# A Fourier stage folded about the middle of each part, with mirror images by matmul, and cross-attention with its query pieces spread over the slots

### Which function is being tuned?

```python
def _L0_attn_ref(x, Wq, bq, Wk, bk, Wv, bv, Wo, bo):   # D=256, H=16, dk=16, S=1024
    Q, K, V = proj(Wq, bq), proj(Wk, bk), proj(Wv, bv)
    qf = jnp.fft.rfft(Q, axis=-2)
    kf = jnp.fft.rfft(K, axis=-2)
    corr = jnp.fft.irfft(qf * jnp.conj(kf), n=S, axis=-2)
    w = lax.top_k(corr.transpose(0, 1, 3, 2), S)[0].transpose(0, 1, 3, 2)
    w = jax.nn.softmax(w, axis=-2)
    out = jnp.einsum('bhti,bhij->bhtj', w, V[:, :, :dk, :])
    return out.transpose(0, 2, 1, 3).reshape(B, S, D) @ Wo + bo

def _L0_xattn_ref(x, encoder_output, Wq, bq, Wkv, bkv, Wo, bo):   # 16 heads of 16
    ...
    att = jax.nn.softmax(jnp.einsum('bhtd,bhid->bhti', q, k) * (1.0 / np.sqrt(D)), axis=-1)
    y = jnp.einsum('bhti,bhid->bhtd', att, v)
    ...

x = _layernorm(x + _L0_attn_ref(x, ...), axis=-1)
x = _layernorm(x + _L0_xattn_ref(x, ctx_1024, ...), axis=-1)
x = _layernorm(x + _L0_ffn_ref(x, ...), axis=-1)
```

### What does the change do?

In the first stage each folded part is split once more, into the sum and the difference of itself and its mirror image about its middle. Cosines then need only the sum and sines only the difference, so each table has half the rows. The mirror image crosses partitions and is made by TensorE, by a matmul with a reversed identity (`turn_back`); `folding` is now followed by `folding_back`, which runs on VectorE after the first chunk of the cross spectrum. In the inverse transform cosine and sine parts are computed apart for half the lags, and VectorE adds and subtracts them for both halves. One operand is copied out of PSUM by ScalarE first. Loops over batch elements are unrolled. The wait for the inverse tables moves behind the first element's forward transform and projections. In cross-attention a query projection now covers two tiles in place of four; even slots have a transpose piece ahead of the turned weights and a projection behind them, and odd slots one projection.

```diff
--- before.py
+++ after.py
...
+    fold, fwd_odd = t["kblk_mem"], t["vblk_mem"][:, 0:KT, :]
     even = sb("even", [P, 4, D])
     fwd_even = sb("fwd_even", [P, 4, 256])
-    inv_odd = sb("inv_odd", [P, 4, 512])
-    inv_even = sb("inv_even", [P, 4, 256])
+    inv_odd = sb("inv_odd", [P, 4, 256])
+    inv_even = sb("inv_even", [P, 5, P + 1])
+    halves = sb("halves", [P, 4, D])
+    quarters = sb("quarters", [P, 2, 2, D])
+    z_even = sb("z_even", [P, KT, 256])
...
+    split = prod[:, :, :].rearrange("p (h c) n -> p h c n", h=2)
...
+            for b in range(B):
+                pool.wait_ge(halved, 3 * (b + 1))
+                pool.tensor_tensor(X[:, b * TPB:(b + 1) * TPB, :], X[:, b * TPB:(b + 1) * TPB, :],
                                    bo[:, :].unsqueeze(1).broadcast_to([P, TPB, D]), ALU.add).then_inc(bo_added, 1)
             pool.wait_ge(spectrum, 4 * B)
             pool.memset(ones_row[:, :], 1.0).then_inc(zeroed, 1)
-            pool.memset(fwd_odd[:, :, 0:HP * VW], 0.0).then_inc(zeroed, 1)
+            pool.memset(v_mem, 0.0).then_inc(zeroed, 1)
         @block.tensor
         def _(pe):
+            def turn_back(b):
+                pe.wait_ge(halved, 3 * b + 1)
+                for n in range(2):
+                    mm = pe.matmul(ps[0][:, n * D:(n + 1) * D], mirror, halves[:, 3 - n, :], start=True, stop=True)
+                mm.then_inc(mirrored, 1)
+                pe.wait_ge(halved, 3 * b + 3)
+                for n in range(2):
+                    mm = pe.matmul(ps[1][:, n * D:(n + 1) * D], mirror, quarters[:, n, 1, :], start=True, stop=True)
+                mm.then_inc(mirrored, 1)
             def forward(b):
-                pe.wait_ge(folded, b + 1)
+                pe.wait_ge(folded, 2 * b + 1)
                 for c in range(KT):
-                    for k in range(4):
-                        mm = pe.matmul(ps[c][:, :], fold[:, k, c * P:(c + 1) * P], fwd_odd[:, k, :],
-                                       start=(k == 0), stop=(k == 3))
+                    cs = slice(c * P, (c + 1) * P)
+                    for r in range(2):
+                        for k in range(2):
+                            mm = pe.matmul(ps[c][:, r * 256:(r + 1) * 256], fold[:, 2 * r + k, cs],
+                                           fwd_odd[:, k, r * 256:(r + 1) * 256], start=(k == 0), stop=(k == 1))
                     mm.then_inc(spectrum, 1)
+                    if c == 0:
+                        pe.wait_ge(folded, 2 * b + 2)
                     for h in range(2):
-                        for k in range(2):
-                            mm = pe.matmul(ps[2 + c][:, h * 256:(h + 1) * 256],
-                                           fold[:, 4 + 2 * h + k, c * P:(c + 1) * P], fwd_even[:, 2 * h + k, :],
-                                           start=(k == 0), stop=(k == 1))
+                        for r in range(2):
+                            mm = pe.matmul(ps[2 + c][:, (2 * h + r) * P:(2 * h + r + 1) * P], fold[:, 4 + 2 * r + h, cs],
+                                           fwd_even[:, h, r * P:(r + 1) * P], start=True, stop=True)
                     mm.then_inc(spectrum, 1)
             def batch(b, last):
@@ -738,16 +771,19 @@
                         mm.then_inc(v_done, 1)
                 for i, f in enumerate(SEQ):
                     r, q = f // 4, f % 4
-                    if i < 4 and i % 2 == 0:
-                        pe.wait_ge(corr_done, 2 + KT * b - 1 + i // 2)
+                    bank = ps[BANKS[i % 4]]
+                    if i in (0, 2):
+                        need(pe, parted, 2 * b - 1 + i // 2 if b else 0)
                     elif i >= 4:
                         pe.wait_ge(qk_copied, 8 * b + i - 3)
                     for k in range(KT):
-                        mm = pe.matmul(ps[4 + i % 4][:, :], xfT[:, k, r, q * P:(q + 1) * P], w_qk[:, k, :],
+                        mm = pe.matmul(bank[:, :], xfT[:, k, r, q * P:(q + 1) * P], w_qk[:, k, :],
                                        start=(k == 0), stop=(k == KT - 1 and f != 3))
                     if f == 3:
-                        mm = pe.matmul(ps[4 + i % 4][:, :], f0[:, :], b_qk[:, :], start=False, stop=True)
+                        mm = pe.matmul(bank[:, :], f0[:, :], b_qk[:, :], start=False, stop=True)
                     mm.then_inc(qk_done, 1)
+                    if i == 5 and not last:
+                        turn_back(b + 1)
                 if last:
                     pe.wait_ge(vblk_done, KT)
                     pe.wait_ge(v_copied, KT)
@@ -758,29 +794,36 @@
                 else:
                     forward(b + 1)
-                pe.wait_ge(cross_done, 1 + 3 * b + 1)
+                if b == 0:
+                    pe.wait_ge(inv_in, 32)
+                pe.wait_ge(cross_done, 3 * b + 1)
                 for c in range(KT):
                     cs = slice(c * P, (c + 1) * P)
-                    pe.wait_ge(qk_copied, 8 * b + 6 + 2 * c)
+                    even = ps[BANKS[c]]
+                    pe.wait_ge(qk_copied, 8 * b + 5 + c)
+                    pe.matmul(even[:, 0:P - 1], cross[:, 7, cs], inv_even[:, 1, 0:P - 1], start=True, stop=True)
+                    pe.matmul(even[:, P - 1:256], cross[:, 3, cs], inv_even[:, 0, :], start=True, stop=False)
+                    pe.matmul(even[:, P - 1:256], cross[0:1, 7, cs], inv_even[0:1, 4, :], start=False, stop=True)
                     for h in range(2):
-                        for n in range(2):
-                            mm = pe.matmul(ps[5 + 2 * c][:, h * 256:(h + 1) * 256], cross[:, 2 + h + 4 * n, cs],
-                                           inv_even[:, 2 * h + n, :], start=(n == 0), stop=(n == 1))
+                        mm = pe.matmul(even[:, 256 + h * P:256 + (h + 1) * P], cross[:, 2 + 4 * h, cs], inv_even[:, 2 + h, 0:P],
+                                       start=True, stop=True)
                     mm.then_inc(inv_even_done, 1)
-                pe.wait_ge(cross_done, 1 + 3 * b + 3)
+                pe.wait_ge(cross_done, 3 * b + 3)
                 for c in range(KT):
                     cs = slice(c * P, (c + 1) * P)
-                    for n, f in enumerate((0, 1, 4, 5)):
-                        mm = pe.matmul(ps[4 + 2 * c][:, :], cross[:, f, cs], inv_odd[:, n, :], start=(n == 0), stop=(n == 3))
+                    pe.wait_ge(qk_copied, 8 * b + 7 + c)
+                    for r in range(2):
+                        for k in range(2):
+                            mm = pe.matmul(ps[BANKS[2 + c]][:, r * 256:(r + 1) * 256], cross[:, 4 * r + k, cs],
+                                           inv_odd[:, 2 * r + k, :], start=(k == 0), stop=(k == 1))
                     mm.then_inc(inv_odd_done, 1)
             pe.wait_ge(fwd_in, 32)
+            turn_back(0)
             forward(0)
             pe.wait_ge(qk_in, 64)
...
+                    act.activation(qk[:, f, :], ps[BANKS[i % 4]][:, :], ACT.Identity).then_inc(qk_copied, 1)
                 if not last:
                     turned(b + 1)
+                else:
+                    take_vwo()
+                act.wait_ge(inv_even_done, KT * (b + 1))
+                need(act, parted, 2 * b - 1)
+                act.activation(z_even[:, :, :], bank_pairs[:, 1, :, 0:256], ACT.Identity).then_inc(z_copied, 1)
+                act.wait_ge(inv_odd_done, KT * (b + 1))
+                need(act, corr_done, b)
+                act.activation(z_odd[:, :, :], bank_pairs[:, 0, :, 0:256], ACT.Identity)
+                act.activation(lags_odd[:, :, :, 255:256],
+                               bank_pairs[:, 0, :, :].rearrange("p c (h n) -> p c h n", h=2)[:, :, :, 255:256],
+                               ACT.Identity).then_inc(z_copied, 1)
...
             def folding(b):
-                lo, hi = X[:, ds(b * TPB, 4), :], X[:, ds(b * TPB + 4, 4), :]
-                ch = Chain(dve, fold_steps, b)
-                dve.tensor_tensor(fold[:, 0:4, :], lo, hi, ALU.subtract)
+                if 0 < b < B - 1:
+                    dve.wait_ge(x_in[b], 16 * min(b, 2))
+                lo, hi = X[:, b * TPB:b * TPB + 4, :], X[:, b * TPB + 4:(b + 1) * TPB, :]
+                ch = Chain(dve, halved, 3 * b + 1)
+                need(dve, halved, 3 * b)
+                need(dve, folded, 2 * b)
+                need(dve, corr_done, b - 1)
+                dve.tensor_tensor(halves[:, :, :], lo, hi, ALU.subtract).then_inc(halved, 1)
                 ch.link(dve.tensor_tensor(even[:, :, :], lo, hi, ALU.add))
-                dve.tensor_tensor(fold[:, 4:6, :], even[:, 0:2, :], even[:, 2:4, :], ALU.subtract)
-                dve.tensor_tensor(fold[:, 6:8, :], even[:, 0:2, :], even[:, 2:4, :], ALU.add).then_inc(folded, 1)
+                dve.tensor_tensor(quarters[:, 0, :, :], even[:, 0:2, :], even[:, 2:4, :], ALU.subtract)
+                dve.tensor_tensor(quarters[:, 1, :, :], even[:, 0:2, :], even[:, 2:4, :], ALU.add).then_inc(halved, 1)
+            def folding_back(b):
```

(200 more changed lines are left out.)

39 lines of the change are left out of this document (14 added, 25 removed).

### What does the profiler show before the change?

One profiled execution on the slowest core, in us unless ns is written; L12 is line 12 of the kernel. 1 busy time (PEld: TensorE's weight loads), 2 busy tenths in 40 slices (PEclk: granted clock), 3 DMA queues, 4 the chain that ended last, 5 costly groups with the idle time before them and its releaser, 6 DMA issues. The chain is left out here.

```text
span 1614.2 us, 44641 instructions
## 1 busy us (share of the span) xinstructions
PE 1503.1 (93%) x18412; PEld 1069.3 (66%) x18412; DVE 1121.1 (69%) x1679; ACT 869.4 (54%) x1578; POOL 378.7 (23%) x601
## 2 busy tenths in 40 slices
PE   6999699986899999999999999999998849999997
PEld 3555366654554666666666666666656739999997
DVE  4546488887768988988989889889855643333332
ACT  1222356654454888888888888888884301111111
POOL 4110222212432111111111111111110114444453
PEclk9999799999999999999999999999999859999999
DMA  7000000000333111111111111111104836565562
GB/s 231 1 0 20 21 2 1 1 1 1 118 137 107 35 42 39 37 42 38 38 42 36 39 42 34 42 38 39 41 13 149 280 131 200 187 214 189 207 199 76
DMA packets 80332, 125.41 MB, mean 78 GB/s; under 512 B 22243, under 2 KB 46437, under 8 KB 80134
## 3 DMA queue, kind: packets, MB, share of 16 engines
q1 hardware_dynamic: 74518, 107.24, 22.1%
q0 software_dynamic: 5616, 15.34, 2.6%
HBM read 96.03 MB, written 26.08 MB: 76 GB/s over the span
## 5 line engine op out<-in xcount | busy, mean ns | idle before, releaser
L548 DVE TENSOR_REDUCE sb_m_mx<-banks 128x1 f32<-128x1024 f32 x512 | 603.5, 1219 | 76.9 <-PE banks L307 68.9
L470 ACT ACTIVATE sb_m_pT<-banks 128x512 f32<-128x512 f32 x1024 | 556.4, 595 | 110.7 <-PE banks L336 99.7
L336 PE MATMUL banks<-sb_m_q,sb_m_k 99*32 99x512 bf16 x4096 | 466.7, 380 | 2.3 <-DMA sb_m_q<-sb_m_mx_parts 1.3
L307 PE MATMUL banks<-sb_m_k,sb_m_q 96*32 96x512 bf16 x4096 | 359.9, 379 | 0.7 <-DVE sb_m_mx L548 0.5
L351 PE MATMUL banks<-sb_m_pT,sb_m_v 128*32 128x256 f32 x4096 | 314.6, 378 | 0.7 <-ACT sb_m_pT L470 0.7
L336 PEld LDWEIGHTS banks<-sb_m_q,sb_m_k 99*32 99x32 bf16 x4096 | 177.8, 95 | 81.8 <-ACT sb_m_pT L470 5.9
L351 PEld LDWEIGHTS banks<-sb_m_pT,sb_m_v 128*32 128x32 f32 x4096 | 175.8, 109 | 60.0 <-ACT sb_m_pT L470 1.2
L307 PEld LDWEIGHTS banks<-sb_m_k,sb_m_q 96*32 96x32 bf16 x4096 | 158.3, 96 | 76.4 <-DVE sb_m_mx L548 6.3
L2331 ACT ACTIVATE sb_e_hT<-banks 128x512 f32<-128x512 f32 x78 | 46.6, 597 | 238.1 <-PE banks L2291 238.1
L228 POOL CAST sb_m_mx_parts<-sb_m_mxT 8x128 bf16<-8x128 f32 x64 | 18.1, 284 | 574.7 <-issue 563.9
L2291 PEld LDWEIGHTS banks<-sb_e_xT,w 128*128 128x128 f32 x1248 | 148.2, 195 | 4.3 <-DVE sb_e_xT L2341 2.4
(11 more groups left out here) (221 smaller groups left out, 1891.2 us busy)
## 6 DMA issues: line engine op xcount, KB each, us to landing
w<-in_w SPq DMA_DIRECT2D x47, 1024.0 KB, 5.2
sb_m_q<-q_parts SPq DMA_DIRECT2D x384, 32.0 KB, 1.8
sb_m_k<-k_parts SPq DMA_DIRECT2D x384, 32.0 KB, 1.8
q_parts<-sb_m_parts SPq DMA_DIRECT2D x24, 256.0 KB, 2.4
k_parts<-sb_m_parts SPq DMA_DIRECT2D x24, 256.0 KB, 2.4
X<-in_x SPq DMA_DIRECT2D x4, 1024.0 KB, 10.8
x_rows<-X SPq DMA_DIRECT2D x8, 512.0 KB, 9.1
z_rows<-sb_g_zs SPq DMA_DIRECT2D x8, 512.0 KB, 5.0
```

What stands on the lines that cost most here:

```text
L307: mm = pe.matmul(ps[2 * (k % 2) + h][c:c + 32, :], q_s[0:R, i, k * P + c:k * P + c + 32], k_s[0:R, i, h * 512:(h + 1) * 512], start=True, ...
L336: mm = pe.matmul(ps[rotating(use)][c:c + 32, :], k_s[:, i2, m * P + c:m * P + c + 32], q_s[:, i2, h * 512:(h + 1) * 512], start=True, stop ...
L470: act.activation(pT[:, m, h * 512:(h + 1) * 512], ps[rotating(f"b{m}{h}")][:, :], ACT.Exp).then_inc(exped, 1)
L548: dve.tensor_reduce(mx[:, par % 2, k:k + 1], pz[:, 2 * (k % 2):2 * (k % 2) + 2, :].rearrange("p q n -> p (q n)"), AX.X, ALU.max).then_inc( ...
```

### How long did it take before?

| | before |
|---|---|
| Device time, median of 3 runs | 1615.43 us (1614.52 to 1617.5) |
| Profiled execution, its own time | 1616.15 us |
| Its span in the trace | 1614.2 us, mean granted TensorE clock 0.973 |
| PE busy | 1503.1 us (93%) |
| DVE busy | 1121.1 us (69%) |
| ACT busy | 869.4 us (54%) |
| POOL busy | 378.7 us (23%) |

### What was expected?

TensorE, never resting in the first stage, was taken as the bound, with VectorE's chain holding back part of the gain. 1615.4 us less 13 for three batches and 6 for the head gave about 1597 us, range 1584 to 1610.

### Faster or slower?

Change in run time: -1.6%.

| | before | after |
|---|---|---|
| Device time, median of 4 runs | 1614.97 us (1612.93 to 1617.5) | 1588.70 us (1584.35 to 1591.77) |
| Profiled execution, its own time | 1616.15 us | 1584.35 us |
| Its span, mean granted clock | 1614.2 us, 0.973 | 1582.4 us, 0.975 |
| PE busy, DVE busy | 1503.1 us, 1121.1 us | 1473.8 us, 1141.2 us |
| First instruction of cross-attention | 177.6 us | 153.1 us |

The ratio of after to before is 0.9841, 95% interval 0.9825 to 0.9856: about 26 us faster. The profiled execution of after is the fastest of its four; the others took 1588.18 to 1591.77 us. So the two traces lie 31.8 us apart where the medians lie 26.3 apart. Places inside the first stage, up to its last batch, compare within 0.7 us between traces (the first projection starts at 19.04 to 19.68 us in the four profiles with the same head); the difference of whole spans does not.

The account below looks back on a forecast made before the run.

Parts of the forecast that it names:

- The batches: First stage, three batches: period falls from 35.6 to near 31.2 us, 4.4 less each, 13 us in all.
- The columns, 8.3 us a batch: First-stage transforms: 12,288 columns a batch become 7,426, taking 8.3 us from TensorE's 35.6 and leaving 27.3.
- The wait that GpSimd causes, 4 us a batch: First stage: GpSimd's bias addition delays VectorE's first cross-spectrum chunk, so TensorE waits about 4 us before the forward transform.
- The head, 6 us, to about 19 to 20 us: Before the first projection: 25.97 us becomes about 19 to 20 by shorter forward transform and later inverse-constants wait, some 6 us.
- The last batch, nothing: End of the first stage: no net gain, as the recombination before the maxima is longer.
- Cross-attention, nothing: Cross-attention: 0 to 2 us lost in the slots and 1.6 us won at its start, counted as nothing.
- the worst case: First stage: rests halve forward and inverse matmul speed in three batches, about 11 us each; about 1628 us; slower 0.04.
- the milder case: Whole kernel: TensorE's rests lower its granted clock, giving about 1606 us; no chance of its own stated.

### Why was the prediction right, and where it was off?

**The main cause.** The kernel is faster by 26.3 us (1614.97 to 1588.70) because TensorE, which filled the first stage without a rest between 26 and 160 us, has fewer columns to multiply there: the stage ends 24.5 us earlier (177.6 to 153.1 us), and the new first stage with the old cross-attention alone was 21.5 us faster. A batch takes 30.63 us in place of 35.62; with GpSimd's addition moved out of the way it takes 28.41. Issuing the matmuls of the inverse's odd part twice lengthened each batch by 3.46 us for 3.45 us of matmuls and the stage by 13.9 us, so matmuls come out in the time one for one.

**Faster, and by how much.** Forecast: 1597 us, 18 less, range 1584 to 1610. Measured: 1588.7 us. The direction and the engine that sets the time were right; the gain was put 8 us too low. The batches brought 2.7 us more than forecast, the head 0.9, the last batch 1.9 and cross-attention 2.4. That the batches came so near is in part luck: the gain in columns was put 1.1 us a batch too high and the loss by GpSimd's interference about 2 us too high, and the two errors partly cancel.

**The columns, 8.3 us a batch.** Nearly right. The forecast took 8.3 us from a batch of 35.6. With the new wait removed by holding GpSimd's addition back, a batch takes 28.41 us, 7.2 less than 35.62. Most of the missing 1.1 us is the even part of the inverse: its 1,282 columns should take 2.15 us at 0.43 us for a pass of 512, and they take 76.20 - 73.19 = 3.0. Its matmuls were cut into pieces of 127 to 129 columns. The pair of passes of a one-row matmul that adds a single frequency starts at 73.73 and the next matmul only at 74.15, 0.42 us; two passes of 127 columns cost 0.23 us. Another 0.2 us is the price of a pass: from start to start 16 passes took 97.31 - 90.45 = 6.86 us, 0.43 each, where the forecast divided a duration of 7.03 us that includes the last one's end.

**The wait that GpSimd causes, 4 us a batch.** The mechanism was right and its size was off. The forecast said that GpSimd's addition of the bias would be released just when VectorE begins the cross spectrum, about 9 us after a batch begins, would hold that work back by about 4 us, and that TensorE would wait as long. The start was right (58.05 - 49.03 = 9.0 us). The multiplication by VectorE that starts beside GpSimd's addition did take 4.53 us in place of 0.69, and TensorE did wait before the forward transform, but 1.24, 1.95 and 1.96 us. The step that failed is passing the whole delay on: the folds had 1.8 us of slack (ready at 62.64 us, taken at 64.41 when the addition is out of the way), and only the rest of the 3.84 us came through. With the addition moved to a rest of VectorE the three waits were zero, the stage ended 4.5 us earlier and the kernel took 1581.5 us. In the kernel before the same addition was harmless: VectorE waited for ScalarE through most of it, its multiplication took 1.58 us in place of 0.69, and TensorE had work enough. So the three full batches brought 15.7 us and not 13. The Trainium skill, page "GPSIMD Engine Reference", section "Specifications", says that GpSimd's SBUF interfaces are shared with VectorE, with contention when VectorE's instruction has two SBUF inputs. The trace agrees: the multiplication, with both inputs in SBUF, began at 58.05 us and ended at 62.58, 0.55 us after GpSimd's addition (57.51 to 62.03).

**The head, 6 us, to about 19 to 20 us.** Right: the first projection started at 19.04 us, 6.9 us earlier. The forecast named a shorter forward transform, which is 3.1 us (12.4 to 9.3, mirror images included), and a later wait for the inverse tables, 1.9 us (idle time of 2.75 to 0.84). It left out the third part, 1.9 us: TensorE's first matmul starts at 8.89 us in place of 10.82, when the smaller tables are loaded. With the wait for the inverse tables put back in its old place the start was 22.10 us, 2.2 us of which is that wait.

**The last batch, nothing.** The forecast let a longer recombination by VectorE take back what the inverse gains there. Off by 1.9 us in the kernel's favour: the inverse is 3.9 us shorter (10.33 to 6.46 us), and TensorE's new wait for VectorE takes back only 2.1.

**Cross-attention, nothing.** This step failed, if by little. The forecast was 1.6 us won at the stage's start and 0 to 2 us lost in the slots, because a transpose ahead of the turned weights no longer fills the gap behind them. In fact the half projection behind the weights covered nearly the whole gap: the wait is 0 or 0.25 us where it was 0.68 in half of the slots. Two slots take 11.17 us and not 11.27, so nothing was lost. At the start the traces show 3.5 to 3.8 us: the first normalised tile came 26.6 us after the stage began, and 26.9 with cross-attention changed alone, in place of 30.4. With cross-attention changed alone the kernel took 1611.66 us against 1614.04, 2.4 us faster with an interval of 1 to 4. With the first stage's 24.5 us that makes 26.9, next to 26.3 measured.

**The clock.** The forecast priced a lower clock after TensorE's rests as the less likely case. It was not there in the profile of the kernel after, whose granted clock was 1.00 from 0 to 140 us. In one other profile with the same first stage a rest of 1.96 us was followed by 0.63, and that batch took 32.30 us in place of 30.63. So the risk is real, but the one case seen cost 1.7 us and not the 11 us a batch of the worst case. (Three times 11 us on 1597 make 1630, not the 1628 of the forecast; and for the 1606 of the milder case it gave no working.) It stays open how much of the scatter of whole times (1584.35 to 1591.77 us for one kernel) is such chance. Nor is it settled why the traces put 7.6 us on cross-attention and the timed runs 2.4.

### What carries over to other kernels?

Where an engine never rests, work taken from it comes out in the time, even if another engine gets more to do, until that other engine's chain ends last: VectorE's busy time rose from 1121 to 1141 us and the kernel still gained 26 us, but of the 7.2 us of matmuls taken from a batch 5.2 came out. When the work of one engine shrinks, look at what the others do at that moment: here an addition on GpSimd, harmless while VectorE waited, began to hold VectorE's first multiplication, and one wait on a semaphore moved it away for another 4.5 us of the stage. A delay reaches the bound engine only less the slack of the chain, so subtract it before summing.

### What did the runs show of the hardware?

- An addition of 128x2048 elements by GpSimd (4.52 us) held a VectorE multiplication with both inputs in SBUF that began 0.54 us after it: it took 4.53 us in place of 0.69 and ended 0.55 us after the addition. The kernel before shows one such case (5.00 us); in the kernel after it is so in each of three batches (3.88, 4.53 and 4.54 us). A reciprocal of VectorE that reads PSUM was not held: begun at 188.44 us beside an addition of GpSimd from 188.38 to 189.12, it took 1.75 us, and all 32 of them took 1.74 to 1.76.
- A rest of TensorE of 1.96 us was followed by a lower granted clock in one case (0.63 over the next 4 us); seven other rests of 1.95 to 1.98 us, one in the same profile and two in each of three others, were not. A rest of 3.07 us at 19 to 22 us was followed by 0.63 between 22 and 26 us.
- A matmul with a one-row operand and 129 columns kept TensorE for 0.42 us, longer than the 0.31 us of the full matmul of 129 columns before it (73.42 to 73.73). One of 512 columns kept it for 1.05 us (22.64 to 23.69), where two full passes of 512 take 0.86.
